# Two-operand VectorE operations of a graph and session kernel written as scalar-tensor-tensor instead of tensor-tensor

## What was changed

Ten tensor-tensor operations of VectorE, all with both operands in SBUF, become scalar-tensor-tensor operations on the same operands. The first operand is multiplied by 1.0 and the old operation follows as the second one. Shapes, types, order, waits and signals stay the same. Operations with an operand in PSUM (L1213, L1220, L1258, L1368) stay as they are.

```diff
@@ -1195,7 +1195,7 @@
                 dve.wait_ge(vchain, i * (3 * CSTEPS) + (c0 + 3 * (k - CSTEPS)))
                 v.scalar_tensor_tensor(pick, ali_f, 0.0, here, ALU.is_equal, ALU.mult).then_inc(vchain, 1)
                 dve.wait_ge(vchain, i * (3 * CSTEPS) + (c0 + 3 * (k - CSTEPS) + 1))
-                v.tensor_tensor(cidx_f, cidx_f, pick, ALU.add).then_inc(vchain, 1)
+                v.scalar_tensor_tensor(cidx_f, cidx_f, 1.0, pick, ALU.mult, ALU.add).then_inc(vchain, 1)
                 v.tensor_scalar(ali_f, ali_f, -1.0, None, ALU.add).then_inc(vchain, 1)
 
             def select_group(j, use, g):
@@ -1235,13 +1235,14 @@
                 v.tensor_scalar(elow_i, ecol, CB - 1, None, ALU.bitwise_and).then_inc(sort_step, 1)
                 v.tensor_scalar(shift, first_bc[:, bass.ds(g0, PART)], float(W), None, ALU.subtract).then_inc(sort_step, 1)
                 dve.wait_ge(sort_step, sort_at(n, 3))
-                v.tensor_tensor(erel.rearrange("p (a q) -> p a q", q=Q),
-                                rowrel[:, bass.ds(e0, EDGES)].rearrange("p (a q) -> p a q", q=Q),
-                                shift.unsqueeze(2).broadcast_to([P, PART, Q]), ALU.add).then_inc(sort_step, 1)
+                v.scalar_tensor_tensor(erel.rearrange("p (a q) -> p a q", q=Q),
+                                       rowrel[:, bass.ds(e0, EDGES)].rearrange("p (a q) -> p a q", q=Q), 1.0,
+                                       shift.unsqueeze(2).broadcast_to([P, PART, Q]), ALU.mult, ALU.add).then_inc(sort_step, 1)
                 dve.wait_ge(sort_step, sort_at(n, 4))
                 v.tensor_scalar(erel, erel, shift[:, 0:1], float(W), ALU.subtract, ALU.subtract).then_inc(sort_step, 1)
-                v.tensor_tensor(block_hot, eblock_i.unsqueeze(2).broadcast_to([P, EDGES, BLK]),
-                                iota[:, 0:BLK].unsqueeze(1).broadcast_to([P, EDGES, BLK]), ALU.is_equal).then_inc(sort_step, 1)
+                v.scalar_tensor_tensor(block_hot, eblock_i.unsqueeze(2).broadcast_to([P, EDGES, BLK]), 1.0,
+                                       iota[:, 0:BLK].unsqueeze(1).broadcast_to([P, EDGES, BLK]), ALU.mult, ALU.is_equal
+                                       ).then_inc(sort_step, 1)
                 dve.wait_ge(sort_step, sort_at(n, 6))
                 v.scalar_tensor_tensor(ecode, elow_i, float(U_SCALE), erel, ALU.mult, ALU.add).then_inc(sort_step, 1)
                 hot = block_hot.rearrange("p (a q) b -> p a q b", q=Q)
@@ -1249,7 +1250,8 @@
                 v.tensor_copy(run[:, :, 0, :], hot[:, :, 0, :]).then_inc(sort_step, 1)
                 for r in range(1, Q):
                     dve.wait_ge(sort_step, sort_at(n, 7 + r))
-                    v.tensor_tensor(run[:, :, r, :], run[:, :, r - 1, :], hot[:, :, r, :], ALU.add).then_inc(sort_step, 1)
+                    v.scalar_tensor_tensor(run[:, :, r, :], run[:, :, r - 1, :], 1.0, hot[:, :, r, :], ALU.mult, ALU.add
+                                           ).then_inc(sort_step, 1)
 
             def sort_rank(n):
                 dve.wait_ge(order_done, n + 1)
@@ -1257,7 +1259,7 @@
                 run = order.rearrange("p (a q) b -> p a q b", q=Q)
                 v.tensor_tensor(run, run, order_ps.unsqueeze(2).broadcast_to([P, PART, Q, BLK]), ALU.add).then_inc(sort_step, 1)
                 dve.wait_ge(sort_step, sort_at(n, 16))
-                v.tensor_tensor(order, order, block_hot, ALU.mult).then_inc(sort_step, 1)
+                v.scalar_tensor_tensor(order, order, 1.0, block_hot, ALU.mult, ALU.mult).then_inc(sort_step, 1)
                 dve.wait_ge(sort_step, sort_at(n, 17))
                 v.tensor_reduce(erank, order, AX.X, ALU.add).then_inc(sort_step, 1)
                 v.tensor_reduce(most_row, erel, AX.X, ALU.max).then_inc(sort_step, 1)
@@ -1272,13 +1274,15 @@
                 es, k = slice(4 * e, 4 * e + 4), e % 2
                 if e >= 2:
                     dve.wait_ge(eighth_done, n * EIGHTHS + (e - 1))
-                v.tensor_tensor(slot_hot[:, k, :, :], iota[:, 1:P + 1].unsqueeze(1).broadcast_to([P, 4, P]),
-                                erank[:, es].unsqueeze(2).broadcast_to([P, 4, P]), ALU.is_equal).then_inc(sort_step, 1)
-                v.tensor_tensor(recs[:, k, :, 0:BLK], block_hot[:, es, :],
-                                ecode[:, es].unsqueeze(2).broadcast_to([P, 4, BLK]), ALU.mult).then_inc(sort_step, 1)
-                eval_ = val[:, bass.ds(n * (SPAN * Q) + (DIRECT * Q + 4 * e), 4)]
-                v.tensor_tensor(recs[:, k, :, BLK:2 * BLK], block_hot[:, es, :],
-                                eval_.unsqueeze(2).broadcast_to([P, 4, BLK]), ALU.mult).then_inc(sort_step, 1)
+                v.scalar_tensor_tensor(slot_hot[:, k, :, :], iota[:, 1:P + 1].unsqueeze(1).broadcast_to([P, 4, P]), 1.0,
+                                       erank[:, es].unsqueeze(2).broadcast_to([P, 4, P]), ALU.mult, ALU.is_equal
+                                       ).then_inc(sort_step, 1)
+                v.scalar_tensor_tensor(recs[:, k, :, 0:BLK], block_hot[:, es, :], 1.0,
+                                       ecode[:, es].unsqueeze(2).broadcast_to([P, 4, BLK]), ALU.mult, ALU.mult
+                                       ).then_inc(sort_step, 1)
+                value = val[:, bass.ds(n * (SPAN * Q) + (DIRECT * Q + 4 * e), 4)]
+                v.scalar_tensor_tensor(recs[:, k, :, BLK:2 * BLK], block_hot[:, es, :], 1.0,
+                                       value.unsqueeze(2).broadcast_to([P, 4, BLK]), ALU.mult, ALU.mult).then_inc(sort_step, 1)
 
             def sort_decode(n):
                 dve.wait_ge(eighth_done, n * EIGHTHS + EIGHTHS)
@@ -1376,7 +1380,8 @@
             def second_rows(q, i, n):
                 scaled_rows(q, n, 1)
                 dve.wait_ge(loaded["Erow"], q * 16 + (16 if n == QB else 32))
-                v.tensor_tensor(erow[:, 0:n, :], erow[:, 0:n, :], gnat_b[:, bass.ds(q * QB, n), :], ALU.add).then_inc(n_sum, 1)
+                v.scalar_tensor_tensor(erow[:, 0:n, :], erow[:, 0:n, :], 1.0, gnat_b[:, bass.ds(q * QB, n), :], ALU.mult, ALU.add
+                                       ).then_inc(n_sum, 1)
                 dve.wait_ge(n_sum, q + 1)
                 v.scalar_tensor_tensor(hrow[:, 0:n, :], erow[:, 0:n, :], 1.0 / (LAYERS + 1), hrow[:, 0:n, :], ALU.mult, ALU.add
                                        ).then_inc(n_add, 1)
@@ -1388,7 +1393,8 @@
                 dve.wait_ge(q_rn, q * 2 + 1)
                 v.reciprocal(rn[:, 1, 0:n], nmx[:, 1, 0:n]).then_inc(q_rn, 1)
                 dve.wait_ge(q_rn, q * 2 + 2)
-                v.tensor_tensor(grow[:, 0:n, :], hrow[:, 0:n, :], over(rn[:, 1, 0:n], n), ALU.mult).then_inc(q_g, 1)
+                v.scalar_tensor_tensor(grow[:, 0:n, :], hrow[:, 0:n, :], 1.0, over(rn[:, 1, 0:n], n), ALU.mult, ALU.mult
+                                       ).then_inc(q_g, 1)
 
             def split_units(q, i, n):
                 dve.wait_ge(q_m, q + 1)
```

## The program it belongs to

```python
def spmm(h):
    return jax.ops.segment_sum(adj_val[:, None] * h[adj_col], adj_row, num_segments=N)
h = E; acc = E
for _ in range(2):
    h = _l2norm(spmm(h)); acc = acc + h
graph_item_embs = acc / 3
hidden = graph_item_embs[items]                      # 512 x 50 x 128
seq_hidden = jnp.take_along_axis(hidden, alias_inputs[..., None], axis=1)
mask = (inputs != 0)[..., None]
hs = jnp.sum(seq_hidden * mask, axis=1) / jnp.sum(mask, axis=1)
nh = jnp.tanh(jnp.concatenate([pos_b, seq_hidden], axis=-1) @ w1)
nh = sigmoid(nh @ glu1_w.T + glu1_b + (hs @ glu2_w.T)[:, None, :])
sess_emb = jnp.sum((nh @ w2 * mask) * seq_hidden, axis=1)
scores = 12.0 * _l2norm(sess_emb) @ _l2norm(graph_item_embs).T   # 512 x 12500
```

## The kernel as it stood

| what | before |
|---|---|
| time, median of 3 runs | 3325.06 us (3322.09 to 3326.59) |
| time of the profiled execution | 3329.53 us |
| its span | 3327.4 us |
| PE, POOL, DVE, ACT busy in the span | 2708.3, 2396.0, 1883.9, 1416.4 us |
| gathers of layer 1, first and last start | 5.9 and 1500.1 us |
| gathers of layer 2, first and last start | 1522.4 and 2901.2 us |
| one gather on POOL, min, median, max, layer 1 | 896, 945, 3366 ns |
| one gather on POOL, min, median, max, layer 2 | 892, 944, 1460 ns |
| chain that ended last, by engine | POOL 62%, issue 22%, PE 9% |
| PE busy from 100 to 700 us | 517.62 of 600 us |
| L1275 tensor-tensor, 512 f32, x120 | 81.8 us, 682 ns each |
| L1277 and L1280 tensor-tensor, 196 f16 to f32, x120 each | 42.3 us each, 352 and 353 ns each |
| L1243 tensor-tensor, 1568 int32 and f32 to f16, x15 | 27.0 us, 1797 ns each |
| L1260 tensor-tensor, 1568 f16, x15 | 14.6 us, 975 ns each |
| L1252 tensor-tensor, 196 f16, x105 | 28.1 us, 267 ns each |
| L1379, L1391 tensor-tensor, 512 f32, x24 each | 693 and 692 ns each |
| L1381 scalar-tensor-tensor, 512 f32, x24 | 704 ns each |
| L1198 tensor-tensor, L1196 scalar-tensor-tensor, 200 f32, x50 each | 367 and 357 ns each |

### Profiler output for the unedited kernel

How to read it: one execution, slowest core, us unless ns; L and a number is a source line. 1 busy time by engine, 2 the same in 40 slices (tenths; PEclk the granted TensorE clock), 3 DMA queues, 4 the chain that set the end, 5 groups by cost and what they waited for, 6 DMA issues and landing times.

```text
span 3327.4 us, 60800 instructions
## 1 busy us (share of the span) xinstructions
PE 2708.3 (81%) x17381; PEld 2315.5 (70%) x17382; DVE 1883.9 (57%) x5953; ACT 1416.4 (43%) x2927; POOL 2396.0 (72%) x2376
## 2 busy tenths in 40 slices
PE   4899888888888888885988898888888888825667
PEld 3888777777777777773877777777777777713334
DVE  7675657656667665643555556655465455425444
ACT  2444334434344343441644454444445445423444
POOL 7677777777777777775777777777777777647640
PEclk7999999989999999985999999989899999956778
DMA  8222122212222212224222222222222222259995
GB/s 148 48 53 54 49 52 54 55 49 55 50 52 53 55 49 53 55 56 130 56 60 71 61 71 64 68 62 67 59 71 67 61 71 71 56 73 93 142 152 186
DMA packets 220989, 237.40 MB, mean 71 GB/s; under 512 B 118062, under 2 KB 169352, under 8 KB 220776
## 3 DMA queue, kind: packets, MB, share of 16 engines
q0 software_dynamic: 78976, 168.25, 24.9%
q1 hardware_dynamic: 141800, 67.10, 7.3%
HBM read 190.32 MB, written 44.87 MB: 71 GB/s over the span
## 4 chain that ended last, share of the span: by engine, by line
POOL 62%; issue 22%; PE 9%; DMA 3%; DVE 2%; ACT 1%; POOLq 0%; another core or an unknown queue 0%; DVEq 0%; SPq 0%; ACTq 0%
POOL arena L545 59%; POOL gnat L545 3%; PE py L634 2%; PE win L645 2%; DMA gnat<-gm_scratch,cidx 1%; DMA arena<-gm_scratch,cidx 1%; PE win L614 1%; PE pt L678 1%; PE py L614 0%; PE py L818 0%; DVE arena L1205 0%; PE win L851 0%; PE win L853 0%; PE win L852 0%; ACT temps L946 0%
## 5 line engine op out<-in xcount | busy, mean ns | idle before, releaser
L545 POOL DMA_INDIRECT arena<-in_L_rec_E,idx_ring x1084 | 1153.5, 1064 | 345.5 <-issue 327.3
L545 POOL DMA_INDIRECT arena<-h_scratch,idx_ring x1084 | 1049.7, 968 | 351.6 <-issue 328.9
L1227 DVE TENSOR_SCALAR stages<-arena,stages 128x288 f32<-128x288 f32 x1470 | 548.2, 433 | 862.8 <-PE win L645 852.7
L634 PE MATMUL py<-gnat,arena 128*128 128x128 f32 x5880 | 849.5, 305 | 4.1 <-ACT arena L926 4.1
L634 PEld LDWEIGHTS py<-gnat,arena 128*128 128x128 f32 x5880 | 794.8, 217 | 6.3 <-ACT arena L926 5.0
L645 PE MATMUL win<-stages 128*128 128x288 f32 x2940 | 792.4, 412 | 0.2 <-DVE stages L1227 0.2
L1205 DVE TENSOR_SCALAR arena<-arena 128x128 f32<-128x128 f32 x2176 | 591.8, 360 | 175.3 <-issue 111.9
L614 PE MATMUL win<-arena 128*128 128x128 f32 x2896 | 485.9, 310 | 192.2 <-DMA arena<-h_scratch,idx_ring 115.7
L645 PEld LDWEIGHTS win<-stages 128*128 128x128 f32 x2940 | 543.4, 196 | 117.9 <-DVE stages L1227 0.3
L614 PEld LDWEIGHTS win<-arena 128*128 128x128 f32 x2896 | 406.6, 210 | 261.0 <-DMA arena<-h_scratch,idx_ring 141.2
L912 ACT ACTIVATE arena<-pm,stages 128x512 f16<-128x512 f32 x780 | 474.0, 659 | 117.0 <-PE pm L624 108.4
(11 more groups left out here) (211 smaller groups left out, 1876.6 us busy)
## 6 DMA issues: line engine op xcount, KB each, us to landing
scores<-stages SPq DMA_DIRECT2D x24, 768.0 KB, 21.9
arena<-in_L_rec_E,idx_ring POOLq DMA_INDIRECT x1084, 2.5
arena<-h_scratch,idx_ring POOLq DMA_INDIRECT x1084, 2.5
gm_scratch<-temps SPq DMA_DIRECT2D x48, 256.0 KB
h_scratch<-temps SPq DMA_DIRECT2D x24, 256.0 KB
small<-in_L_rec_E SPq DMA_DIRECT2D x24, 256.0 KB
scores<-arena SPq DMA_DIRECT2D x8, 768.0 KB, 4.1
arena<-gm_scratch,cidx POOLq DMA_INDIRECT x100, 15.4
```

Of the source, the lines that this page charges most:

```text
L545: nc.gpsimd.indirect_dma_start(dst, None, src, bass.IndirectOffsetOnAxis(ap=index, axis=0)).then_inc(s, 16)
L634: last = mm(brow_ps[:, c * D:(c + 1) * D], oh[:, h, c * P:(c + 1) * P], gnat_b[:, 2 * b + h, :], start=h == 0, stop=h == 1)
L1227: v.tensor_scalar(bsel[:, u % 2, c, :], iota, brow[:, at], bval[:, at], ALU.is_equal, ALU.mult).then_inc(bsel_ready, 1)
```

## Forecast, written ahead of the run

Both layers were taken as bound by GpSimd issuing gathers. About 95 us saved in layer 1 and 15 us in layer 2, 110 us in all, gave 3216 us, between 3180 and 3262.

## Timing with the edit

About level: a run takes 0.34% more time than it did.

The kernel takes 3337.0 us after the change (median of 9 runs, 3331.81 to 3343.86) beside 3325.57 us before (9 runs, 3320.94 to 3334.52). The ratio is 1.0034, with a 95% interval of 1.0024 to 1.0044: 11.4 us slower, where 109 us faster was forecast.

A forecast was written before the change was run, and what follows sets the result against it.

The forecast's parts named there:

- their stretch: Gather time above the 945 ns median: 129 us in layer 1, 26 us in layer 2; about 110 us expected to go.
- lost to TensorE: Layer 1: TensorE, busy 518 of 600 us, lets 6 to 7 of 8.6 us a period arrive, about 95 us.
- does not hold a gather: Gathers beside the sort: the changed form, even with two SBUF operands, leaves them unstretched, removing at most 155 us.
- one pair of rows: Gathers said to meet operations of same size and phase: 1.44 us with tensor-tensor, 0.94 us with scalar-tensor-tensor.
- 22 us of VectorE, mostly in slack: Sort's f16 operations may lose their rate: 15 x 0.82 + 105 x 0.09 us, 0.6 us a period before TensorE's wait.
- TensorE's wait for the sort: Layer 1: TensorE waits about 8 us a period for the sort on VectorE, and this wait stays.
- The rival: Sort's scalar-tensor-tensors stretch gathers just as tensor-tensors did, and the 22 us lengthen them: 3345 us; chance of slower 0.04.

## Review

### Why the prediction was wrong

**That gathers set the time of layer 1, and that their stretch is worth about 110 us: right.** Writing the slot comparison of the sort as four tensor-scalar operations, with one SBUF tensor each, took the gathers of layer 1 from 1153.5 to 1063.2 us and the kernel from 3315.11 to 3229.41 us, although VectorE worked 24 us more. I had counted some 34 us of the stretch of layer 1 (95 of 129 us arriving) as lost to TensorE. It hardly took over: 90.3 us went from the gathers, 10.1 us came back as longer gaps between them (345.5 to 355.6), and 85.7 us went from the time.

**That a scalar-tensor-tensor of two SBUF operands does not hold a gather: wrong, and this is the step that failed.** I took it from one pair of rows: a tensor-tensor 0.06 us ahead of a gather that took 1.44 us, and a scalar-tensor-tensor 0.03 us *behind* a gather that took 0.94 us. I called these the same phase. They are two sides of an edge. After the change the last product of the second layer's normalisation (L1396), now a scalar-tensor-tensor and 0.06 us ahead, gives 1.44 us, and a scalar-tensor-tensor 0.01 us ahead gives 0.94 us and takes 0.74 us itself in place of 0.69. The timeline of the kernel before already had both counterexamples. The very scalar-tensor-tensor of my pair, 0.05 us ahead of another gather, stretches it to 1.46 us, and a tensor-tensor with two SBUF operands that starts 0.01 us ahead of a gather stretches it by nothing:

```profile
1790.56 0.69 DVE L1381 SCALAR_TENSOR_TENSOR temps<-small,temps 128x512 f32<-128x512 f32 x1
1790.61 1.46 POOL L545 DMA_INDIRECT arena<-h_scratch,idx_ring  x1 [0.30 <-issue]
...
630.66 1.83 DVE L1243 TENSOR_TENSOR temps<-gnat,arena 128x1568 f16<-128x1568 int32 x1
630.67 0.94 POOL L545 DMA_INDIRECT arena<-in_L_rec_E,idx_ring  x1 [0.30 <-issue]
```

Gathers that start later under a tensor-tensor of this line (L1243) take up to 2.45 us. The Trainium skill says on the page "SBUF — State Buffer", section "Who interferes with whom": "A DVE instruction with two SBUF inputs contends with a GpSimd instruction that reads SBUF". The trace agrees for both forms (1.44 and 1.46 us), if the gather, whose indices lie in SBUF, is taken as such a reader. The number of SBUF operands counts (in the kernel before, 31 gathers that started under a 1.79 us operation with only one took 0.94 to 0.96 us), and the change left it at two everywhere. With only the eight operations changed that are not all f16 the kernel took 3318.92 us beside 3315.11, ratio 1.0011 (0.9997 to 1.0024), and the gathers of layer 1 stayed at 1156.6 us (1153.5 before), so the 110 us that the forecast took off had no source.

**That the f16 operations may lose their rate, 22 us of VectorE, mostly in slack: right in size, wrong in where it counts. This is the main cause of the slowdown.** The running counts (the additions into `run`) went from 267 to 367 ns and the rank product (`order` times `block_hot`) from 975 to 1792 ns, 22.8 us together. The kernel with only these two changed took 3324.6 us beside 3315.11, ratio 1.0033 (1.0020 to 1.0047), as much as the whole change (1.0034). I had looked for the price at TensorE's wait for the sort. Its wait for the counts did grow, by 0.66 us a period (87.3 to 95.2 us in 12 periods), and cost nothing that shows: with the counts alone changed the same wait was 95.7 us, and the kernel was 0.22% faster. The price lies with the rank product. It holds the gather that starts under it until it ends. With the product alone changed that gather took 1.98 us in place of 1.16 in 12 of 15 periods, and the kernel took 3334.57 us beside 3313.34, ratio 1.0068 (1.0050 to 1.0086). The hold is shown for the larger part of this, not for all. The gathers grew by 13.3 us, 11.7 of them under the product, and the time by 21.2 us. TensorE also waited longer for the ranks (9.0 to 19.3 us in 12 periods). With the product done twice as tensor-tensor that wait was 17.7 us, the gathers were no longer than before, and the kernel was 0.25% slower, which leaves some 0.25% of the 0.68% to that wait and to whatever else one more product brings. This is an estimate, as the parts do not add in this kernel.

**Why the parts do not add.** +0.68% for the product and -0.22% for the counts make +0.46%, and the pair has +0.33%. VectorE and GpSimd run in step within a period, and the counts, 0.7 us longer, move the product against the gathers. With both changed, as in the whole change, the product starts 1.20 us ahead of a gather in place of 0.64, so that 1.20 of its 1.79 us are over, and the gather takes 1.40 us:

```profile
548.08 1.79 DVE L1262 SCALAR_TENSOR_TENSOR temps<-temps 128x1568 f16<-128x1568 f16 x1
549.28 1.40 POOL L545 DMA_INDIRECT arena<-in_L_rec_E,idx_ring  x1 [0.30 <-issue]
```

These are lines of the changed kernel. Added over layer 1, the stretch of the gathers by what they meet (an operation under way or within 0.21 us of starting) moved like this:

| us of stretch, layer 1 | before | after |
|---|---|---|
| under the rank product | 2.5 | 8.4 |
| under the block comparison (L1243) | 14.9 | 17.6 |
| with the eighths of the sort (`sort_eighth`, two SBUF operands in each operation) | 99.6 | 94.3 |
| all others | 12.2 | 13.0 |
| sum | 129.2 | 133.3 |

The product added 5.9 us, and the eighths gave 5.3 us back. Their operations kept their length (the slot comparison took 682 and 685 ns), so this is put down to their new phase, and it is luck.

**The rival.** I gave slower 4 chances in 100, with 3345 us for a hold that stays and the f16 time on top of it. The hold did stay, and the time was 3337.0 us. That this is near is partly luck: the gathers of layer 1 grew by 4.2 us and not by some 20, since only the part of a hold that a gather meets counts and the phases moved.

**What is not settled.** The two profiled executions differ by 4.6 us of span, the medians by 11.4 us. In the profiles 4.2 us are the longer gathers of layer 1. The time from the last gather of layer 1 to the first of layer 2 was 22.3 us before (1500.1 to 1522.4) and 25.8 us after (1504.9 to 1530.7), given back in layer 2 and later. It goes with TensorE's granted clock: in the 11 us from 3 us ahead of that last gather, the clock was 1.00 before and 0.69 after (of 2.4 GHz; the two levels are 2.4 and 1.2), and the same 16 matmuls of L634 took 2.00 and 3.73 us. With only the counts, only the product, or the product twice, the clock there was 1.00 and the gap 22.3 or 22.4 us. With only the two f16 operations and with only the eight others it was 0.72 and 0.69, and the gap 25.6 and 25.8 us. With the slot comparison in pieces it was 0.85 and 23.3 us. So a lower clock there did not need a slower product, but with one profile of each kernel it cannot be said whether an edit brings it.

The kernel before took 3325.57 us beside the change, and 3315.11 and 3313.34 us beside the experiments. What the profiles show of that lies behind the last gather of layer 2: 426.2 and 424.6 us from its start to the end of the span in the kernels before and after, and 411.6 to 417.3 us in the six experiments. Why is open, and ratios are taken only with the kernel before that ran beside.

### What to carry to other kernels

Where GpSimd's indirect DMAs set the pace, count the VectorE operations with two SBUF tensors that run beside them. Another opcode with the same operands made no difference that was resolved (ratio 1.0011, 0.9997 to 1.0024, for eight of them), while one operand fewer, in four tensor-scalar pieces, gave 85.7 us for 24 us more of VectorE work. An all-f16 tensor-tensor should stay one, since the scalar-tensor-tensor took 1.8 times as long (1792 against 975 ns). And a pair of rows is no comparison of two forms while the start of each against the gather differs by even 0.09 us: list all the pairs, sorted by that offset, before a rule is made of it.

### What the runs showed of the hardware that I had not expected

- A gather is open to the hold only near its start. In layer 2 of the kernel before, a 0.69 us operation with two SBUF operands that starts 0.06 us ahead stretches it by 0.50 us, 0.33 us ahead by 0.24, 0.47 us ahead by 0.10, and more than 0.6 us ahead or 0.29 to 0.63 us behind by nothing. The stretch is the end of the VectorE operation, less the start of the gather, less about 0.12 us. Where the edge lies is not settled: a lone operation (L1381) that starts 0.10 us behind a gather stretches nothing, while those of two eighths that follow a run of selections (L1227) at 0.12 us behind did, by 2.38 us, and after such a run a scalar-tensor-tensor of 0.36 us (L1196) at 0.17 us behind did, by 0.40 us. The selections themselves, tensor-scalar with one SBUF tensor, stretch a gather by up to 0.1 us (1.00 to 1.09 us).
- A seam between two VectorE operations can let the gather through: 1.15 us with two rank products of 975 ns, against 1.98 us with one of 1792 ns. It need not: the six operations of two eighths without a gap held one gather to 3.32 us. What tells the two cases apart is not shown.
- Page "SBUF — State Buffer" of the Trainium skill (section "SBUF: two separate sides") has the one that starts first hold the shared ports for its whole instruction. In this case that is so for a VectorE operation that starts 0.05 us or more ahead, and not for the gather: a VectorE operation that met the start of one was 0.05 us longer (0.74 against 0.69 us), not 0.9.
